# Query and key rows of the first head group read back by block, and attention's first turn written out apart from the loop

### What does this kernel compute?

```python
x = x + attention(layernorm(x), Wq, Wk, Wv)    # 16 heads of width 16, causal softmax
x = x + ffn(layernorm(x), weight)              # ternary weight 256x256
x = x + experts(layernorm(x), ...)             # router takes 2 of 8
x = x + ffn(layernorm(x), weight)

scores = einsum('bhsd,bhtd->bhst', q, k) / sqrt(16)
scores = where(causal, scores, -inf)
out = einsum('bhst,bhtd->bhsd', softmax(scores), v)
```

### What does the change do?

The twelve loads after step 5 go. In steps 0 to 3 SyncE now waits for the step's four stores and then loads that block of 512 tokens, twelve DMAs of a quarter of the size. In the attention block the constant rows (`max_rows`) are loaded ahead of the second sequence's q and k. The prologue makes 11 maximum steps, not 32. Turn 0 is written out on TensorE, ScalarE, VectorE and GpSimd with an order of its own, and the loop runs turns 1 and 2.

```diff
+def load_qk_block(sp, env, qk_parts, i):
+    for t, (buf, split) in enumerate(((env["q"][0], SPLIT_Q), (env["k"][0], SPLIT_K))):
+        for r, p in enumerate(split):
+            src = qk_parts[t, p, 0:GRP * DH, bass.ds(i * 512, 512)]
+            sp.dma_start(buf[DH * r:DH * (r + 1), :, bass.ds(i * 512, 512)], src.rearrange("(j d) t -> d j t", d=DH))\
+              .then_inc(env["qk_loaded"][0], 16)
...
-                    if left == SBLK // 2 - 2:
-                        for j in range(2):
-                            sp.wait_ge(stored[j], (i + 1) * 32 + 64)
-                        load_qk(sp, env, qk_parts, 0, 0)
-                pipeline(sp, step)
+                    if i < SBLK // BATCH:
+                        sp.wait_ge(stored[p], (i // 2) * 64 + 64 + 64)
+                        load_qk_block(sp, env, qk_parts, i)
+                for i in range(SBLK):
+                    step(i, i % 2, SBLK - 1 - i)
...
-LEAD = 32
+LEAD, FIRST_LEAD = 32, 11
...
-    stream = with_lifts(stream[LEAD:] + ([] if final else stream[:LEAD]))
+    stream = with_lifts(stream[FIRST_LEAD if first else LEAD:] + ([] if final else stream[:LEAD]))
...
+        if first:
+            late = LEAD - FIRST_LEAD
+            target += late
+            ramp = ((0, 0), (4, 17), (12, 41), (24, 73))
+            for (x0, m0), (x1, m1) in zip(ramp, ramp[1:]):
+                if x0 <= x < x1:
+                    target = min(target, m0 + (m1 - m0) * (x + 1 - x0) // (x1 - x0))
...
-                load_qk(sp, env, qk_parts, 1, 0)
                 for b in range(BATCH):
                     sp.dma_start(kb[b][QK_ROWS:S_ROWS], max_rows).then_inc(rows_set, 16)
+                load_qk(sp, env, qk_parts, 1, 0)
...
-                        pe.wait_ge(qk_loaded[b], (g + 1 + ahead) * QK_DMAS * 16)
+                        pe.wait_ge(qk_loaded[b], (g + 1 + ahead + (0 if b else SBLK // 2 - 1)) * QK_DMAS * 16)
...
-                with pe.Fori(0, NGRP - 1) as g:
+                turn(0, first_order, first_pro, first_lifts)
+                with pe.Fori(1, NGRP - 1) as g:
                     turn(g, loop_order)
                 turn(NGRP - 1, final_order)
```

More of the change, by code:

```diff
@@ L507, in with_lifts, with attention_prologue, attention_order @@
     return out
-def attention_prologue():
-    return with_lifts(max_stream()[:LEAD])
-def attention_order(final):
+def attention_prologue(lead):
+    return with_lifts(max_stream()[:lead])
+def attention_order(first, final):
     stream = max_stream()
-    stream = with_lifts(stream[LEAD:] + ([] if final else stream[:LEAD]))
+    stream = with_lifts(stream[FIRST_LEAD if first else LEAD:] + ([] if final else stream[:LEAD]))
     tiles = [(b, q, u) for b, q in attention_blocks() for u in range(4 * (q + 1))]
@@ L586, in phase_attention @@
         ps_o = ctx.enter_context(nc.psum_tensor("at_ps_o", [P, 512], F32))
-        prologue, loop_order, final_order = attention_prologue(), attention_order(False), attention_order(True)
+        prologue, first_prologue = attention_prologue(LEAD), attention_prologue(FIRST_LEAD)
+        first_order, loop_order = attention_order(True, False), attention_order(False, False)
+        final_order = attention_order(False, True)
         kinds = [o[0] for o in loop_order]
@@ L594, in phase_attention @@
         n_slot = sum(k in SLOT_KINDS for k in kinds)
+        first_pro = sum(o[0] in SLOT_KINDS for o in first_prologue)
+        first_lifts = sum(o[0] == "lift" for o in first_prologue)
+        assert first_pro % 2 == 0
+        assert first_pro + sum(o[0] in SLOT_KINDS for o in first_order) == n_pro + n_slot
         assert n_pro % 2 == 0 and n_slot % 2 == 0 and n_score % GRP == 0 and n_value % 2 == 0
@@ L671, in cut_max @@
                     pool.tensor_tensor(nm3[:, :, 2], nm_r[:], nm3[:, :, 1], ALU.subtract).then_inc(nm_ready, 1)
-                for n in range(pro_lifts):
+                for n in range(first_lifts):
                     cut_max(n)
@@ L677, in _, with turn @@
                 ins.then_inc(v_copied[0], 1)
-                def turn(g, order):
+                def turn(g, order, pro_lifts=pro_lifts):
                     n_lift = v = 0
@@ L688, in turn @@
                             t, odd = divmod(v % (n_value // BATCH), 2)
-                            if t < KTILES and odd and (order is loop_order or b == 0):
+                            if t < KTILES and odd and (order is not final_order or b == 0):
                                 if t == 0:
@@ L701, in turn @@
                             following.root_of(pool, q, q % 2)
-                with pool.Fori(0, NGRP - 1) as g:
+                turn(0, first_order, first_lifts)
+                with pool.Fori(1, NGRP - 1) as g:
                     turn(g, loop_order)
@@ L736, in _ @@
                 k = n_lift = 0
-                for step in prologue:
+                for step in first_prologue:
                     if step[0] in SLOT_KINDS and k >= 2:
@@ L746, in _, with turn @@
                 pe.wait_ge(rows_set, BATCH * 16)
-                def turn(g, order):
+                def turn(g, order, n_pro=n_pro, pro_lifts=pro_lifts):
                     s = k = v = n_lift = n_turn = 0
@@ L804, in _, with turn @@
             def _(act):
-                def turn(g, order):
+                def turn(g, order, n_pro=n_pro):
                     s = n = k = 0
@@ L830, in turn @@
                             turn_slot = k
-                with act.Fori(0, NGRP - 1) as g:
+                turn(0, first_order, first_pro)
+                with act.Fori(1, NGRP - 1) as g:
                     turn(g, loop_order)
@@ L917, in turn @@
                         k += kind in SLOT_KINDS
-                with dve.Fori(0, NGRP - 1) as g:
+                turn(0, first_order, first_pro, first_lifts)
+                with dve.Fori(1, NGRP - 1) as g:
                     turn(g, loop_order)
```

### What does the profiler show before the change?

How to read it: one execution, slowest core, us unless ns; L and a number is a source line. 1 busy time by engine, 2 the same in 40 slices (tenths; PEclk the granted TensorE clock), 3 DMA queues, 4 the chain that set the end, 5 groups by cost and what they waited for, 6 DMA issues and landing times. The chain is left out here.

```text
span 2071.9 us, 37364 instructions
## 1 busy us (share of the span) xinstructions
PE 1818.9 (88%) x11313; PEld 1110.6 (54%) x11313; DVE 1186.1 (57%) x1554; ACT 965.9 (47%) x1862; POOL 1048.3 (51%) x1600
## 2 busy tenths in 40 slices
PE   6858999879998799999999765799999999999965
PEld 5723333333333333333332554588888888888854
DVE  5648778667786677878686547233333333333325
ACT  4514666646666466666667531233333333333324
POOL 6524335343353433535344653666666666666625
PEclk9968999989999899999999965799999999999987
DMA  4495265362653626547241740235336653544323
GB/s 157 140 156 122 83 116 152 105 126 83 112 149 104 125 83 113 150 106 179 67 132 60 286 149 22 64 70 191 74 69 198 193 196 70 192 123 144 67 64 123
DMA packets 115235, 254.47 MB, mean 123 GB/s; under 512 B 16142, under 2 KB 63956, under 8 KB 110932
## 3 DMA queue, kind: packets, MB, share of 16 engines
q1 hardware_dynamic: 88924, 205.50, 35.5%
q0 software_dynamic: 26128, 46.59, 9.9%
HBM read 167.06 MB, written 84.97 MB: 122 GB/s over the span
## 5 line engine op out<-in xcount | busy, mean ns | idle before, releaser
L818 ACT ACTIVATE at_probs<-at_ps_s 128x512 f32<-128x512 f32 (+3 forms) x1280 | 597.9, 535 | 426.4 <-PE at_ps_s L767 222.4
L842 DVE TENSOR_REDUCE at_mx<-at_ps_m 128x2 f32<-128x1024 f32 (+3 forms) x640 | 658.2, 1061 | 199.1 <-PE at_ps_m L720 100.4
L720 PE MATMUL at_ps_m<-at_k,at_q 96*128 96x512 bf16 (+3 forms) x1280 | 369.6, 362 | 61.5 <-issue 20.1
L764 PE MATMUL at_ps_s<-at_q,at_k 108*128 108x512 bf16 (+3 forms) x1280 | 372.2, 358 | 35.5 <-issue 13.7
L1467 PE MATMUL mx_ps_x<-w_buf,mx_h_hi 128*128 x1136 | 364.1, 402 | 0.0
L1426 POOL DMA_INDIRECT mx_got<-xn_d,rows_g x284 | 272.8, 961 | 178.3 <-PE mx_ps_h L1460 103.6
L782 PE MATMUL at_ps_o<-at_probs,at_v 128*32 128x512 f32 (+3 forms) x2560 | 303.6, 547 | 4.7 <-ACT at_o_t L826 3.7
L764 PEld LDWEIGHTS at_ps_s<-at_q,at_k 108*128 108x128 bf16 x1280 | 108.6, 98 | 363.2 <-ACT at_probs L818 252.6
L1467 PEld LDWEIGHTS mx_ps_x<-w_buf,mx_h_hi 128*128 128x128 f32 x1136 | 209.1, 189 | 45.4
L1591 DVE TENSOR_TENSOR mx_a_lo<-mx_ps_a,mx_a_hi 128x512 fp32r<-128x512 f32 x71 | 49.1, 692 | 310.5 <-ACT mx_a_hi L1561 310.5
L1467 PE MATMUL mx_ps_x<-w_buf,mx_h_lo 128*128 x568 | 225.1, 396 | 0.0
(11 more groups left out here) (203 smaller groups left out, 2711.3 us busy)
## 6 DMA issues: line engine op xcount, KB each, us to landing
wexp<-ex_out SPq DMA_DIRECT2D x96, 512.0 KB, 3.0
w_buf<-wexp SPq DMA_DIRECT2D x32, 1536.0 KB, 15.1
ex_raw<-win_t SPq DMA_DIRECT2D x80, 256.0 KB, 4.6
ex_taps<-taps_t SPq DMA_DIRECT2D x64, 256.0 KB, 4.4
qk_parts<-pj_part SPq DMA_DIRECT2D x32, 384.0 KB, 2.7
at_q<-qk_parts SPq DMA_DIRECT2D x48, 256.0 KB, 8.9
at_k<-qk_parts SPq DMA_DIRECT2D x48, 256.0 KB, 18.3
mx_got<-xn_d,rows_g POOLq DMA_INDIRECT x284
```

The source lines that it names most:

```text
L720: ins = pe.matmul(ps_m[:, slot, i, 0:width], qb[b][0:QK_ROWS, h, rows:rows + P], kb[b][0:QK_ROWS, h, ch * 512:ch * 512 + width], start=Tru ...
L764: ins = pe.matmul(ps_s[:, s % S_BANKS, 0:width], kb[b][0:S_ROWS, h, u * P:(u + 1) * P], qb[b][0:S_ROWS, h, q0:q0 + width], start=True, sto ...
L818: act.activation(probs[:, unit % 2, h, 0:width], ps_s[:, s % S_BANKS, 0:width], ACT.Exp, scale=SCORE_SCALE).then_inc(exped, 1)
L842: dve.tensor_reduce(mx[:, q % 2, qt, 2 * pair:2 * pair + 2, ch], ps_m[:, slot, :, 0:width], AX.X, ALU.max).then_inc(slot_read, 1)
```

### What were the times without the change?

| what | value |
|---|---|
| time, median of 3 runs | 2079.25 us (2077.28 to 2080.96) |
| profiled execution, its own time | 2073.71 us |
| span in its trace | 2071.9 us |
| TensorE busy | 1818.9 us (88%) |
| VectorE busy | 1186.1 us (57%) |
| ScalarE busy | 965.9 us (47%) |
| maximum step, reduction (L842) | 640, mean 1061 ns |
| maximum step, matmul (L720), two or more a step | 1280, mean 362 ns |
| exponential (L818) | 1280, mean 535 ns |

### What was expected?

The prediction took transfers, not an engine, to bound the kernel where the change acts. Its sum was 2079 - 13 + 6 - 26 + 13 - 17 = 2042 us, range 2022 to 2064.

### What happened to the run time?

The kernel now needs 1.7% less time.

The changed kernel takes 2044.38 us (median of four runs, 2038.69 to 2048.57) against 2079.49 us of the kernel before in the same comparison: a ratio of 0.9834, with a 95% interval of 0.9817 to 0.985. That is 35.1 us less; the forecast was 2042 us. The profiled execution took 2044.62 us and its trace spans 2042.8 us, 29.1 us less than the one before; that traced execution before was 5.8 us quicker than its kernel's median, which is the difference to 35.1 us.

What follows compares the result with a forecast made beforehand.

Steps and rivals of the forecast that it cites:

- one jump back of the attention loop: Attention loop: two jumps back become one, removing TensorE idle times of 6.92 and 10.05 us; 17 us less.
- entering the loop stalls like the jump: Step from the written-out turn 0 into the loop: if it stalls as a jump does, about 2059 us.
- The earlier opening of attention: End of projection: with loads spread by block over the first four steps, attention opens about 13 us earlier.
- 6 us come back: Projection: SyncE waits for each step's stores and issues twelve loads before the next; estimated 6 us longer.
- The feared way to slower: Block loads: a 1 KB packet costs as much as 4 KB, 26 us per load, about 2110 us; slower overall 0.06.
- The stretch from the opening to the first score: Start of attention: the 26.2 us in which TensorE makes no score go, the 2.75 us row-load wait among them.
- the 21 maximum steps: First turn: they return at about 0.6 us a step on a full TensorE, adding 12 to 13 us.

### Why the forecast met the time, and which of its terms were wrong

The prediction gave 2042 us and 2044.38 us were measured, but three of its five terms were off, and their errors cancelled: that the sum came so close is luck.

The main cause of the measured gain is the jump that is gone. The prediction took one jump back of the attention loop out and priced it at 17 us, TensorE's idle time of 6.92 and 10.05 us. With the first turn written out and nothing else changed the kernel took 2052.09 us against 2076.32 us: 24.2 us. The mechanism was right: the step straight into the loop costs nothing (13.1 us from the last output copy of one turn to the first of the next, where the jump made it 33.9 us), and the other outcome that the prediction named, that entering the loop stalls like the jump, is out. The size was too small. The stretch at the jump was 20.8 us longer, not 17; between its two idle times and behind them TensorE's granted clock was 0.50, that is 1.2 GHz (412 to 432 us in the kernel before), and 1.00 at the straight step, which may be the rest of it but was not run apart. The one jump left also became cheaper, 27.9 us to the next block's copy and not 34.1: TensorE's second idle time there is 3.24 us and not 10.05. The prediction did not have that, and why it does is open.

What the jump waits for was tested by moving the bulk loads of q and k away from it: with the jumps in place and a DMA share (mean busy share of the core's 16 DMA engines) of 0.02 TensorE idled 3.3 us and not 17 us. That the idling is instructions that come late behind saturated transfers is inferred from this: the profile lists instruction queues among the DMA queues, but ties no idle time to them. The Trainium skill's page "Runtime: NRT & Kernel Launch", section "Instruction fetch mechanics", says that the sequencer fetches ahead only in sequence, by DMA, and that a taken branch out of its window has to fetch its target first. The trace agrees in both halves: straight code showed no stall at a DMA share of 1.04 (TensorE busy for 4.00 of 4 us), and the jump did.

The earlier opening of attention was priced at 13 us less, of which 6 us would come back as a longer projection. It gave 12.7 us, and nothing came back: GpSimd's last split in the projection ends at 117.02 us, before at 117.43. The step that failed here is "6 us come back". The first five projection steps are 13.1 us apart on GpSimd in both kernels (in the changed one its splits start at 32.76, 45.88, 58.99, 72.07 and 85.18 us), and four stores and twelve loads of SyncE fit into that:

```profile
47.06 3.90 SPq L345 DMA_DIRECT2D qk_parts<-pj_part  x4
53.21 2.68 SPq L235 DMA_DIRECT2D at_q<-qk_parts  x6
55.93 2.77 SPq L235 DMA_DIRECT2D at_k<-qk_parts  x6
60.19 3.87 SPq L345 DMA_DIRECT2D qk_parts<-pj_part  x4
```

SyncE is through with issuing this block's loads at 58.7 us and has the next stores at 60.2 us. The feared way to slower, that a packet of 1 KB costs as much as one of 4 KB and a block's loads take 26 us, did not come: each of these loads lands 2.5 to 2.6 us (median) after its issue, and twelve are issued in 5.5 us.

The stretch from the opening to the first score was forecast to shrink by 26 us and did so by 26.1 us. The price of that is the term that failed most. The prediction let the 21 maximum steps that leave the prologue come back in the first turn at 0.6 us a step on a full TensorE, 12 to 13 us; the first turn became 35.7 us longer, so that shortening the prologue from 32 steps to 11 lost time. With 32 steps in the prologue and the rest of the change kept the kernel took 2032.69 us, 11.7 us less than the changed one: its first score came 24.0 us later, but its first turn took 36.5 us less. Two causes show. TensorE stood 8.80 us for GpSimd, whose expansion of an expert piece waited for a transfer queued behind the q and k loads; with those pieces loaded first the wait was 0.90 us and the time 2037.25 us. And the prediction took a full TensorE for what limits the moved steps. In the turn's first three output blocks VectorE's busy time is 22 us higher with the short prologue than with 32 steps (84.8 against 62.8 us: 21 reductions of about 1.05 us), and TensorE, far from full, idles for 23 of 113 us where it idled for 4 of 75.5: besides the wait for GpSimd it stands 14.0 us for VectorE, against 3.4 us. TensorE's own busy time rises by 18 us (89.7 against 71.7 us), not by 12 to 13; its granted clock in the first block is 0.75 on average against 0.90. In the prologue the 21 steps took 24 us, near VectorE's 22 us for them. How much of the remaining loss is VectorE's reductions, the waits around each lift or the clock was not run apart.

The sum of the stretches in the traces: the forecast took 6 us too much for a longer projection, 23 us too little for the moved steps, and 15 us too little off for the jumps and the last turn. That leaves 2 us. By the runs, the first turn written out gave 24.2 us, the loads by block with the constant rows ahead another 19.4 us, and the shorter prologue took about 11.7 us back.

### What carries over to other kernels?

A loop's jump back should not meet bulk transfers: look at what is queued when the loop turns, and write a pass out where the engines idle there with nothing to wait for. Moving the transfers instead took the idle time away here too, but gave no gain, since they then held up others (2076.5 us, one execution). Before work moves out of a prologue into a full stage, price it on every engine that it uses there, and look at who stands in line with it: the engine that is fullest in the new stage (TensorE here) need not be the one that the moved work has to wait for (VectorE and GpSimd here). A time that was forecast rightly is no proof of its terms; the parts have to be run alone.

### What did the runs show of the hardware?

- A jump back of the loop cost TensorE about 17 us of idle time at a DMA share of 1.01 to 1.06 in the kernel before, 10.0 us in the changed kernel (6.78 and 3.24 us, share 1.03), and 3.3 us at 0.02 with the bulk loads moved away; straight code at 1.04 cost none.
- The q and k reads, each onto 16 partitions, move some 115 to 133 GB/s in bulk, while windows in which the projection's stores run reach 297 to 307 GB/s. The Trainium skill's page "SBUF — State Buffer", section "Door 1: The DMA port swizzle", has 104 GB/s measured for partitions 0 to 15, since they reach only 4 of 16 ports. The trace lies somewhat above that, at 118 GB/s ahead of the first turn.
- A transfer queued behind 3 MB of such reads reaches its engine over 25 us after its issue: one expert piece issued at 126.2 us let GpSimd start at 153.53 us, where such a transfer lands 4.4 to 4.7 us after its issue in the median of the whole kernel. With the second sequence's loads moved into the next turn GpSimd waited 26.46 us for another.
